# A first pass of attention twelve units ahead instead of sixteen, with the chain of the softmax shift moved to steps 3 and 4

**Profiler page.** How to read it: one execution, slowest core, us unless ns; L and a number is a source line. 1 busy time by engine, 2 the same in 40 slices (tenths; PEclk the granted TensorE clock), 3 DMA queues, 4 the chain that set the end, 5 groups by cost and what they waited for, 6 DMA issues and landing times.

```text
span 1196.4 us, 19801 instructions
## 1 busy us (share of the span) xinstructions
PE 1148.6 (96%) x5960; PEld 503.8 (42%) x5960; DVE 845.3 (71%) x1192; ACT 992.0 (83%) x2106; POOL 820.8 (69%) x861
## 2 busy tenths in 40 slices
PE   6885989999999999999999999999999999999998
PEld 5872223333333333333333333333333333333687
DVE  5877666777777777777777777777777777774387
ACT  4554888899899988888998998888899989988564
POOL 6871897777777777677777777777777777778500
PEclk9995999999999999999999999999999999999999
DMA  8853111111111111111111111111111111100012
GB/s 274 266 174 107 32 34 37 42 42 42 42 43 39 40 36 37 35 38 42 43 42 41 42 42 42 36 35 42 42 41 42 42 42 40 42 5 2 1 63 80
DMA packets 58363, 66.20 MB, mean 55 GB/s; under 512 B 25249, under 2 KB 35730, under 8 KB 58258
## 3 DMA queue, kind: packets, MB, share of 16 engines
q1 hardware_dynamic: 57698, 64.15, 18.9%
q10 hardware_dynamic: 560, 0.79, 0.2%
HBM read 49.17 MB, written 15.73 MB: 54 GB/s over the span
## 4 chain that ended last, share of the span: by engine, by line
PE 83%; POOL 3%; ACT 3%; DVE 2%; issue 2%; POOLq 0%; ACTq 0%; DVEq 0%
PE ps L1035 39%; PE ps L1007 17%; PE ps L1022 10%; PE ps L1059 9%; PE ps L1050 3%; PE ps L957 2%; POOL key_sums L884 2%; ACT probs L1210 1%; DVE negm L1313 1%; ACT ps L1160 1%; POOL xs L919 1%; PE ps L981 1%; PE ps L730 1%; PE ps L972 0%; DVE values L1253 0%
## 5 line engine op out<-in xcount | busy, mean ns | idle before, releaser
L1313 DVE TENSOR_REDUCE negm<-ps 128x1 f32<-128x1024 f32 x512 | 625.3, 1223 | 277.8 <-PE ps L1007 274.6
L884 POOL TENSOR_TENSOR key_sums<-key_sums,probs 128x512 f32<-128x512 f32 x384 | 491.2, 1279 | 201.2 <-ACT probs L1210 191.0
L1210 ACT ACTIVATE probs<-ps 128x512 f32<-128x512 f32 x1024 | 559.0, 604 | 77.5 <-PE ps L1022 71.9
L1035 PE MATMUL ps<-probs,values 128*64 128x512 f32 x2048 | 551.7, 617 | 0.3 <-DVE ctx_even L1329 0.2
L1160 ACT ACTIVATE ps<-ps,negm 128x1024 f32<-128x1024 f32 x256 | 279.7, 1093 | 12.9 <-DVE negm L1313 12.9
L1007 PEld LDWEIGHTS ps<-k,q 48*128 48x128 f32 x1024 | 97.1, 187 | 429.9 <-issue 248.7
L1007 PE MATMUL ps<-k,q 48*128 48x512 f32 x1024 | 258.4, 505 | 20.3 <-ACT ps L1160 17.1
L1022 PE MATMUL ps<-q,k 50*128 50x512 f32 x1024 | 209.4, 405 | 2.4 <-ACT probs L1210 2.3
L1035 PEld LDWEIGHTS ps<-probs,values 128*64 128x64 f32 x2048 | 107.2, 135 | 158.2 <-ACT probs L1210 91.5
L1059 PE MATMUL ps<-wo_h,late 128*128 128x256 f32 x512 | 123.0, 305 | 1.0 <-DVE q L721 1.0
L881 POOL TENSOR_TENSOR key_sums<-probs 128x512 f32<-128x512 f32 x64 | 81.6, 1274 | 55.0 <-ACT probs L1210 55.0
(11 more groups left out here) (93 smaller groups left out, 932.3 us busy)
## 6 DMA issues: line engine op xcount, KB each, us to landing
q<-qk_parts SPq DMA_DIRECT2D x384, 64.0 KB, 2.5
qk_parts<-late SPq DMA_DIRECT2D x16, 512.0 KB, 3.5
k<-qk_parts SPq DMA_DIRECT2D x64, 128.0 KB
k<-qk_parts SPq DMA_DIRECT2D x64, 64.0 KB
q<-shift_rows SPq DMA_DIRECT2D x256, 2.0 KB
out_dram<-values SPq DMA_DIRECT2D x16, 256.0 KB, 2.1
xs<-in_L_attn_x_dram SPq DMA_DIRECT2D x7, 512.0 KB, 5.6
probs<-in_x_dims_dram SPq DMA_DIRECT2D x5, 512.0 KB, 4.4
```

Source lines behind the costliest of these rows:

```text
L884: nc.gpsimd.tensor_tensor(total, total, new, ALU.add).then_inc(b_sum, 1)
L1035: mm = nc.tensor.matmul(ps[h * DV:(h + 1) * DV, bank_ctx, :], values[:, rows, g * DV:(g + 1) * DV], probs[:, n % RING, h, :], start=(kt == ...
L1210: nc.scalar.activation(probs[:, n % RING, h, :], ps[:, bank_scores(n, h), :], ACT.Exp).then_inc(b_exp2, 1)
L1313: nc.vector.tensor_reduce(negm[:, pb % 4, j % TPB:j % TPB + 1], ps[:, bank:bank + 2, :], AX.XY, ALU.max, negate=True).then_inc(b_max, 1)
```

**Starting point.**

| what | value |
|---|---|
| time, median of 3 runs | 1198.7 us (1198.63 to 1199.96) |
| the profiled execution's own time | 1198.16 us |
| its span | 1196.4 us |
| TensorE busy | 1148.6 us (96%) |
| ScalarE busy | 992.0 us (83%) |
| VectorE busy | 845.3 us (71%) |
| GpSimd busy | 820.8 us (69%) |
| TensorE busy from 220 to 1090 us | 870.0 us of 870 |
| store of the shift (L806), issue to landing | 1.4 us |

**Task.**

```python
qg = q.reshape(B, N_KV, GROUP, L, D_K)
scores = jnp.einsum('bkgqd,bkld->bkgql', qg, k) / D_K ** 0.5
probs = jax.nn.softmax(scores, axis=-1)
ctx = jnp.einsum('bkgql,bkle->bkgqe', probs, v)
ctx = ctx.reshape(B, N_HEADS, L, D_V).transpose(0, 2, 1, 3).reshape(B, L, N_HEADS * D_V)
x = x + ctx @ W_out + b_out
```

**Change tried.** LEAD is 12 instead of 16. The logarithm (`log_sum`) goes from step 0 to step 3, behind the sum of exponentials issued in that step. The subtraction and the low part (`new_shift`, `low_shift`, GpSimd) and the high part (`high_shift`, ScalarE) go from steps 0 and 1 to step 4; on GpSimd both stand ahead of the step's `add_keys`. The transpose (`turn_shift`, VectorE) goes from step 2 to step 4, behind the maximum of that step. Ahead of the loop, block 0's logarithm comes one sum and its transpose one maximum earlier.

```diff
-LEAD = 16
+LEAD = 12
...
-            at_shift, at_split, at_turn = 0, 1, 2
+            at_shift, at_turn = 3, 4
...
                 for n in range(UNITS):
                     pb, kt = n // TPB, n % TPB
+                    if kt == at_turn and pb + 1 < BLOCKS:
+                        new_shift(pb + 1)
+                        low_shift(pb + 1)
                     if kt > 0:
                         add_keys(n)
-                    if kt == at_shift and pb + 1 < BLOCKS:
-                        new_shift(pb + 1)
-                    if kt == at_split and pb + 1 < BLOCKS:
-                        low_shift(pb + 1)
...
                 for j in range(0, LEAD - 1, 2):
                     sum_exp(j)
+                    if j == TPB - 2:
+                        log_sum(0)
                     if j == TPB:
-                        log_sum(0)
                         high_shift(0)
                 for n in range(UNITS):
                     pb, kt = n // TPB, n % TPB
                     probabilities(n)
-                    if kt == at_shift and pb + 1 < BLOCKS:
-                        log_sum(pb + 1)
-                    if kt == at_split and pb + 1 < BLOCKS:
+                    if kt == at_turn and pb + 1 < BLOCKS:
                         high_shift(pb + 1)
...
                     if n + LEAD - 1 < UNITS and summed(n + LEAD - 1):
                         sum_exp(n + LEAD - 1)
+                    if kt == at_shift and pb + 1 < BLOCKS:
+                        log_sum(pb + 1)
...
                 for j in range(LEAD):
                     row_max(j)
-                    if j == TPB + 1:
+                    if j == TPB:
                         turn_shift(0)
```

**Forecast.** TensorE, never idle mid-kernel, was taken as the bound, stalling for late shift rows: 47 us in 59 blocks, plus 2, less 3 at the start, gave 1245 us. Expected 1244 us, between 1218 and 1260; slower 0.84.

**Effect.** Slower: a run takes 5.2% more time than it did.

The changed kernel takes 1260.8 us (median of 4 runs, 1258.68 to 1261.43) against 1198.66 us of the kernel before beside it: 1.0516 times as long, 95% interval 1.0500 to 1.0532. That is 62 us slower.

The account below looks back on a forecast made before the run.

Parts of the forecast that it names:

- the gain of 4 us at the start: Start of the second pass: its first product follows the transfers alone, about 4 us earlier, less 1 us at the end.
- the price of the blocks with small GpSimd operations: Fifteen blocks with small GpSimd operations in step 3, together with the first four blocks' stall: 2 us more.
- A lead of twelve changes nothing in the middle of the kernel: Mid-kernel, TensorE is never idle, eight units taking 15.7 us; the first pass's lead changes no work there.
- The transpose behind the maximum of step 4: In each block the transpose follows that maximum, ending at 614.52, so row transfers start at 616.3 and rows land late.
- The 0.8: TensorE's stall per block for the late rows, taken from 0.5 to 1.1 us; over 59 blocks 47 us.
- The low end: Lower bound of a block's stall, 0.5 us: rows land no sooner than 619.7, against the weight load at 619.22.
- The high end: Upper bound of a block's stall, 1.1 us: 4.0 us from first issue to product, as in the prologue, gives 620.3.
- 1 for the end: End of the kernel: four full steps replace short ones, costing 1 us, taken off the start's gain of about 4.
- ScalarE and GpSimd deliver in time: In the block shown both should deliver the shift's halves by about 614.2 and not set the row transfers' start.
- The other side: Rows land as quickly as TensorE needs, no block stalls, 3 us gain remains: 1195 us; faster by over 0.2% given 0.12.

**Why the prediction was right in its cause and too low in its time.**

Main cause. The attention runs in blocks of eight steps, 0 to 7. A first pass makes a block's shift, and in step 7 the second pass needs the rows of the next block's. They land too late, in every block: the chain that makes them starts behind the maximum of step 4, and from step 4's first-pass product it takes 7.4 us in the median block (7.57 in the mean) to the product of step 7, where TensorE's own work fills 6.7. The kernel went from 1198.7 to 1260.8 us. With the rows read back by two transfers instead of four, and nothing else altered, it took 1212.5 us, so 48 of the 62 us hang on the last row's arrival. The same edit in the kernel before, where the rows come early, changed nothing (1199.4 us).

The forecast was 1244 us, 16.8 too low. Two of its terms failed: the gain of 4 us at the start (point 4), and the price of the blocks with small GpSimd operations (points 3 and 5).

1. *A lead of twelve changes nothing in the middle of the kernel.* Right. With the lead back at 16 and the chain left in its new place, blocks 5 to 60 lost 54.4 us against the kernel before, and 53.9 in the changed kernel; the whole took 1264.5 us. With a lead of 14 and the chain two steps earlier it took 1197.6 us.

2. *The transpose behind the maximum of step 4, then the store and the read-back, is late for step 7, with nothing to give the time back.* Right. The trace has 62 waits of the second-pass product for these rows, where the kernel before had none (one weight load waited for them, 0.3 us).

3. *Each block stalls for 0.5 to 1.1 us, say 0.8, in 59 blocks; the blocks with small GpSimd operations in step 3 and the first four cost 2 us more together.* The 0.8 was right for an ordinary block: 43 of the blocks 5 to 60 lose 0.80 us in the mean, 0.75 in the median. That is in part luck: 0.8 is the middle of two bounds, and the low one was too low, the high one too high. The low end took the landing of a row from that of the store, 1.4 us after the start of its issue; a row of the read-back takes 1.78 us in the median, of which 0.59 are its issue, and then 0.14 to the product. The high end took 4.0 us from the first issue to the product, as in the prologue (its rows give 110.04 - 105.94, or 4.1), and the blocks have 3.95 in the mean; but it was set against the weight load at 619.22 and not the product at 619.45. The 2 us is the term that failed. The other thirteen of the blocks 5 to 60, those with the GpSimd operations, lose 19.3 us, 8.9 more than 0.8 each. In four of them a store or a read also landed late. Slow transfers of this kind are in the trace of before too, where the store landed after up to 2.9 us and no product waited for it.

4. *The second pass starts about 4 us earlier, behind the transfers alone.* This step failed. The first product came at 109.60 us instead of 110.04, since in the kernel before the rows had themselves landed only at 109.80. The prediction's own 4.0 us from issue to product said so. TensorE then waited 3.5 us for them at the start, and by unit 8 the late rows of block 1 had turned a lead over the kernel before into a lag of 1.4 us. Instead of 4 us of gain the stretch up to block 5 cost 2.1 us.

    What is missing in the forecast is then: 6.1 us up to block 5, 8.9 in the thirteen blocks, 3.0 in the last three blocks (6.4 lost, where 0.8 each and 1 for the end were forecast), less the 2 us that were allowed for: 16, about the 16.8 that it was too low.

5. *ScalarE and GpSimd deliver in time and do not set the chain.* Right for most blocks. In the blocks with 1/deviation in step 3 the subtraction on GpSimd starts 1.37 us behind step 4's first-pass product instead of 0.17, and the store 2.4 us or more instead of 1.98: there GpSimd sets the chain. This is read from the rows; no run moved these operations. A cost beside the chain was missed as well: the logarithm in step 3 pushes step 4's exponentials back, and step 4 takes 3.25 instead of 3.02 us. In the changed kernel this costs nothing beyond the stall, as TensorE waits for the same chain anyway: with the logarithm moved alone the kernel took 1262.6 us. Once the rows are early it counts: moved beside the two transfers it brought 1212.5 us down to 1205.2.

6. *The other side*, no stall and 1195 us, did not come in the change as made. The kernel with lead 14 and the chain two steps earlier has no stall in the blocks, at 1197.6 us.

**What to carry to other kernels.**

When a chain goes out to another engine, a queue and DRAM and comes back to the bottleneck engine, add it up from where it leaves that engine to where it returns, and set it against the work in between; while it is shorter it is free, and beyond that each tenth of a microsecond is paid in every round. Add up the worst round too, with the operations that come only in some: the slack that is used up had also hidden small work and slow transfers. A lead between two passes buys room only if the chain is started as early as the lead allows. Work that lies beside such a chain is hidden by it, so a fix that shows nothing alone may show its worth once the chain has been shortened (here 7 us for the logarithm).

**What the runs showed of the hardware.**

Four small read-backs, 2 KB each, cost much to issue: 0.59 to 0.62 us apiece on SyncE's queue, one after another, 2.59 us in all; two of 4 KB took 1.27 us. Twice the bytes in one transfer added almost nothing to its issue. The transfer itself changed little: 1.78 us from the start of issue to landing for 2 KB (median of the waits in the changed kernel, 1.76 at the least, 2.75 at the most), 1.88 to 1.96 for 4 KB in the four places where the kernel with two transfers waited for them. The Trainium skill, page "DMA: Bandwidth & Descriptors", section "Issuing engines are not separate DMA queues", calls the time on the sequencer that starts a transfer usually small beside the transfer; here the traces decide otherwise: the issue is 0.59 of a read's 1.76 us, and with four in a row issuing takes 2.5 of the 3.7 us from the first issue to the last landing.

For 2 KB from DRAM it took 1.76 us from the start of issue to the landing in the block shown, and 1.91 us in one of the kernel with the logarithm moved; the store of 16 KB to DRAM took 1.4 us. The Trainium skill, same page, section "Anatomy of one DMA — SWDGE (gpsimd) path", gives a fixed cost of about 2.0 us for a transfer issued by GpSimd, most of it the way to completion; the transfers from SyncE's queue in these traces mostly stay a little below that number.
